# Post-norm attention and LoRA-expert block on 8 cores: the normalised tokens transposed by a DMA per tile

## The chip, the cores and the metric

The kernel runs on one Trainium2 chip, on 8 cores, with one launch. Each core computes 1024 of the 8192 tokens and reads the 512 tokens before its own as well; no data pass between cores. The time is device microseconds (us) of the slowest core. A core has TensorE (PE, matrix products), VectorE (DVE), ScalarE (ACT), GpSimd (POOL) and SyncE (SP). SP and POOL start the DMA transfers here; SP's go through the queue that the profile calls q1 (hardware_dynamic), POOL's, which also turn float32 into bfloat16 on the way, through q0 (software_dynamic). Both share the core's 16 DMA engines.

## What is computed

The layer is windowed attention with 32 heads, then a base projection with a mixture of low-rank experts, each followed by a layer norm of the sum with its input:

```python
x = layernorm(x + attention(x, Wq, Wk, Wv, Wo, dog_params, sinks))
x = layernorm(x + ffn(x, weight, lora_A, lora_B, router_w))

def ffn(x):                                 # x: [8192, 2048]
    base = x @ weight.T
    probs = softmax(x @ router_w.T)         # 8 experts
    top2 values, divided by their sum -> w_dense [8192, 8]
    Ax = einsum('nd,erd->ner', x, lora_A)   # rank 16 for each expert
    return base + 2 * einsum('ner,ne,eor->no', Ax, w_dense, lora_B)
```

The first layer norm's result is called y below. The products with `weight`, `router_w` and `lora_A` sum over the 2048 features, so TensorE needs y with the features on the partitions, while the layer norm has the tokens there. y therefore has to be transposed once.

## The kernel before

**Order.** All engines' programs are written out by one Python plan: `put` appends an instruction to its engine's queue, with the semaphores that it waits for. There is no scheduler; each engine runs its queue strictly in order, so an instruction that waits holds up all behind it on that engine. A DMA is one item of SP's or POOL's queue ("Y" and "G" in `put`).

**Stages.** First come 16 pairs of heads with their q, k and v projections (to about 648 us). In that stage many of the probability tiles (128x640 bfloat16) are transposed by DMA already (L510, 164 of them, by SP), the others by TensorE (L516). Then follows the projection with Wo: 8 tiles of 128 tokens (t = 0..7) by 4 column blocks of 512 (oc = 0..3), each group 16 matmuls of 128x512 at L562 into one of 7 PSUM banks. `add_chunk` (L588, L594, VectorE) adds a group to the residual R1[t] and takes its statistics. After a tile's fourth block, `norm1` runs: L600 on VectorE, L602 and L605 on ScalarE (logarithm and exponential that give the reciprocal root), L613 on VectorE, which writes y into R1[t]. The tiles 0 to 3 are normalised before the groups of tiles 4 to 7 begin; then 16 groups (oc outermost, t = 4..7 inside) fill TensorE. After each oc, POOL issues the load of the next block of `weight` (`wt`, 128 rows of 8192 elements, L198) into the place of the Wo block just used.

**The transpose of y.** `y_cast` (L620, ScalarE) turns a tile of y into bfloat16 in one of two buffers YB[t % 2]; it waits until that buffer is free. `y_transpose(t, half)` makes 8 TensorE transposes of 128x128 into the PSUM bank psT (L627), and one ScalarE copy (L631, 128x1024) takes them to AT, the buffer that held the attention's output and that the next products read. Two halves make a tile. In the Wo stage the halves of tiles 0 to 3 stand one behind each of the groups 3 to 10, so that a half costs TensorE time between groups. The halves of tiles 4 to 7 stand among the products of the next stage.

**The last stage.** `router(t)` is 16 matmuls of 128x136 (L644), then a chain of 11 small VectorE instructions (L652 to L665) with one exponential on ScalarE (L658) that gives the tile's weighted low-rank input; `scx_transpose` transposes that on TensorE (L670) into psT and ScalarE copies it (L674). `ffn_main` is 16 matmuls of 128x512 (L681), `ffn_low` adds the low-rank part by one matmul (L689). Then come `add_chunk` again, `norm2` (L600, L602, L605, L704, L711, L715) and the store of the result by SP (L719).

The routers of tiles 0 to 3 stand in one row right behind the last Wo group; those of tiles 4 to 7 stand behind the second, fourth, sixth and eighth of the 10 groups that the code lists in `rest`.

Of the kernel before, what the change touches and what calls it, by code (L numbers as in the profile page):

```python
# [13 lines left out]
DM = 2048  # L14
# [97 lines left out]
def build_program(nc):  # L112
# [497 lines left out]
    def norm1(t):  # L610
        ls = LNS[t]
        rs = ln_scales(t)
        ln_tok[t] = r_tok[t] = put("V", lambda v: v.tensor_scalar(  # L613
            f(R1[t], [1, DM]), f(R1[t], [1, DM]), f(ls + 60, [1, 1]), f(ls + 64, [1, 1]),
            ALU.subtract, ALU.mult), after=[rs, stat_tok[t]], mark=True)
        if t in (4, 5):
            y_cast(t)

    def y_cast(t):
        yb_tok[t] = put("S", lambda s: s.activation(b(YB[t % 2], [1, DM]), f(R1[t], [1, DM]),  # L620
# [1 line left out]
                        after=[ln_tok[t], yb_free[t % 2], late_tok[0]], mark=True)  # L622
    yt_tok = {}

    def y_transpose(t, half):
        for k in range(8):
            tok = put("T", lambda e, k=k: e.transpose(  # L627
                p(psT, k * 128, [1, 128]), b(YB[t % 2] + (half * 8 + k) * 128, [1, 128]),
                b(IDB, [1, 128])), after=[yb_tok[t], psT_free[0], t_id], mark=(k == 7))
        yb_free[t % 2] = tok  # L630
        yt_tok[t] = psT_free[0] = put("S", lambda s: s.activation(  # L631
            b(AT + half * 8 * 1024 + t * 128, [1024, 8], [1, 128]),
            p(psT, 0, [128, 8], [1, 128]), ACT.Copy), after=[tok], mark=True)
        if half == 1 and t + 2 in ln_tok:
            y_cast(t + 2)

    scx_tok, scx_free = {}, dict.fromkeys(range(4))
    sct_tok = {}
# [255 lines left out]
        t_rep[k] = vop(lambda v, k=k: v.memset(f(RTS[k] + 32, [1, 8]), HUGE), *late)  # L894
    feed.drain()

    y_cast(0)
    y_cast(1)
    idx = 0
    for oc in range(4):  # L900
        for t in range(4, 8):
            for w in wo_group(t, oc):
                pass
            idx += 1
            if 3 <= idx < 11:
                y_transpose((idx - 3) // 2, (idx - 3) % 2)
        if oc < 3:
            wt_tok[oc + 1] = load_cast(WT[oc + 1], wt_in, (oc + 1) * 128, NI * 512, 8192,
                                       after=[wo_done[oc]])
# [12 lines left out]
    held.append((1, 1) + ffn_main(1, 1))  # L922
    for h in held[2:]:
        ffn_low(*h)
    y_transpose(4, 0)
    rest = [(t, oc) for oc in range(1, 4) for t in range(4)][2:]
    for idx, (t, oc) in enumerate(rest):
        ffn_low(t, oc, *ffn_main(t, oc))
        if idx < 7:
            y_transpose(4 + (idx + 1) // 2, (idx + 1) % 2)  # L930
        if idx in (1, 3, 5, 7):
            router(4 + idx // 2)
        if idx >= 8:
            scx_transpose(idx - 4)
# [75 lines left out]
```

How the kernel before makes its waits and increments, by code:

```python
            def run(eng):  # L70
                for fn, waits, signal in items:
                    for s, v in waits:
                        eng.wait_ge(sems[s], v)
                    ins = fn(eng)
                    if signal is not None:
                        ins.then_inc(sems[signal[0]], signal[1])
# [870 lines left out]
    def finish_all(y):  # L947
        ins = None
        for s in DMA_RING["Y"]:
            if plan.value[s]:
                ins = y.wait_ge(sems[s], plan.value[s])
        return ins
```

## Time and profile before

| | us |
|---|---|
| median of 3 runs | 874.34 |
| their range | 873.76 to 876.27 |
| profiled execution, its slowest core (2), which is its span | 876.8 |
| other cores of that execution | 868.7 to 871.9 |
| TensorE busy, share of the span | 814.2 (93%) |
| VectorE busy | 492.1 (56%) |
| ScalarE busy | 453.1 (52%) |
| chain that ended last, share on TensorE | 80% |

The profile is that of one execution. The page gives busy times of the engines and the 40 slices of the span; the chain that ended last, followed back from the last instruction; and the groups of instructions by line. The trace behind it answers more closely: the timeline of one engine in a stretch with what ended each idle time, the busy times in chosen stretches, and the DMA queues in a stretch. Times in these views count from the start of core 2's span unless another core is named. On the page the granted clock of TensorE is at nine tenths or more of its full speed (2.4 GHz) in nearly all of the slices.

### The profile page before, as it was taken

Reading aid. Unit: us, or ns where it says so; the run is one execution under the profiler, and the core shown is the slowest. Engines: PE = TensorE matmul, PEld = TensorE weight load, DVE = VectorE, ACT = ScalarE, POOL = GpSimd, SP = SyncE. Lnnn points to the kernel's source line nnn. Section 1 sums busy time; section 2 is a strip of 40 time slices with the busy share of each in tenths; the row PEclk is TensorE's granted clock in tenths of the full one; section 3 lists DMA queues with packets and bytes.
Section 4 is the critical chain, followed back from the end, with each engine's and each line's share of the span. In section 5 each row is a group of like instructions: output and inputs, shape, how many; then the busy total and the mean of one; then the engine's idle time right before and its main releaser. Section 6 shows DMA issues by size and latency. Waiting matters only on the chain.

```text
span 876.8 us, 17337 instructions; the slowest of 8 cores (868.7 to 876.8 us)
## 1 busy us (share of the span) xinstructions
PE 814.2 (93%) x5556; PEld 462.1 (53%) x5637; DVE 492.1 (56%) x1276; ACT 453.1 (52%) x993; POOL 123.9 (14%) x233
## 2 busy tenths in 40 slices
PE   3599999979999999999999999998799999998995
PEld 1345565656656647656556566563344445454443
DVE  2026666646666666666666666656565436546443
ACT  2145676746767667676777676765400512134101
POOL 7001302302122031030130114002000000000000
PEclk9889999999999999999999999999799999999998
DMA  9999999797697697797898869739939465003212
GB/s 125 161 168 146 90 137 140 84 141 112 86 173 115 88 158 93 129 151 97 129 114 130 139 130 175 118 74 166 191 84 220 106 121 97 1 1 145 96 49 96
DMA packets 150857, 104.72 MB, mean 119 GB/s; under 512 B 115024, under 2 KB 138576, under 8 KB 149232
## 3 DMA queue, kind: packets, MB, share of 16 engines
q0 software_dynamic: 32544, 53.52, 41.0%
q1 hardware_dynamic: 118224, 50.08, 33.0%
q8 instruction: 47, 0.77, 0.4%
q14 instruction: 42, 0.34, 0.2%
HBM read 117.53 MB, written 8.49 MB: 144 GB/s over the span
## 4 chain that ended last, share of the span: by engine, by line
PE 80%; DMA 6%; DVE 4%; issue 4%; ACT 3%; POOL 1%; SPq 1%; DVEq 0%; ACTq 0%; POOLq 0%
PE psS L379 11%; PE psS L681 10%; PE psS L410 9%; PE psP L410 8%; PE psS L562 8%; PE psP L392 8%; PE psP L379 6%; PE psS L447 5%; PE psT L542 4%; DMA sb<-xt 4%; PE psT L516 4%; PE psS L392 3%; PE psP L562 2%; DMA sb<-sb 2%; ACT sb L492 1%
## 5 line engine op out<-in xcount | busy, mean ns | idle before, releaser
L462 DVE CUSTOM_DVE_ANT_0 sb<-psS,sb 128x640 f32<-128x640 f32 x256 | 218.7, 882 | 170.5 <-PE psS L447 141.4
L492 ACT ACTIVATE sb<-sb 128x641 bf16<-128x641 f32 x256 | 212.3, 830 | 114.9 <-DVE sb L462 107.5
L379 PE MATMUL psS<-sb 128*128 128x512 bf16 x480 | 115.6, 383 | 3.0 <-DMA sb<-wk 1.5
L681 PE MATMUL psS<-sb 128*128 128x512 bf16 (+1 forms) x437 | 98.3, 375 | 0.6
L504 DVE TENSOR_SCALAR sb<-sb 128x640 bf16<-128x640 bf16 x256 | 88.8, 388 | 14.1 <-DVE sb L500 0.5
L410 PE MATMUL psP<-sb 128*128 128x256 bf16 x736 | 86.9, 273 | 0.1
L562 PE MATMUL psS<-sb 128*128 128x512 bf16 x376 | 86.4, 379 | 0.5
L410 PE MATMUL psS<-sb 128*128 128x256 bf16 x736 | 85.4, 273 | 0.0
L392 PE MATMUL psP<-sb 128*128 128x512 bf16 x347 | 81.1, 379 | 2.1 <-issue 1.4
L338 ACT ACTIVATE sb<-sb 128x512 f32<-128x512 f32 (+2 forms) x192 | 76.2, 470 | 6.4 <-DMA sb<-gscr 6.4
L379 PE MATMUL psP<-sb 128*128 128x512 bf16 x257 | 64.7, 387 | 15.2 <-DMA sb<-xt 14.7
L588 DVE TENSOR_TENSOR sb<-psS,sb 128x512 f32<-128x512 f32 (+1 forms) x56 | 38.2, 683 | 70.3 <-PE psS L689 32.8
L410 PEld LDWEIGHTS psS<-sb 128*128 128x128 bf16 x736 | 71.6, 98 | 11.5
L410 PEld LDWEIGHTS psP<-sb 128*128 128x128 bf16 x736 | 69.7, 98 | 14.2 <-issue 6.5
L379 PEld LDWEIGHTS psS<-sb 128*128 128x128 bf16 x496 | 47.7, 99 | 52.7 <-issue 4.7
L532 DVE COPY sb<-psT 128x640 bf16<-128x640 bf16 x84 | 41.1, 489 | 52.4 <-PE psT L516 52.4
L681 PEld LDWEIGHTS psS<-sb 128*128 128x128 bf16 x448 | 43.2, 98 | 48.2
L198 POOL DMA_DIRECT2D sb<-wk x58 | 31.3, 570 | 223.4 <-PE psS L379 166.7
L562 PEld LDWEIGHTS psS<-sb 128*128 128x128 bf16 x386 | 37.0, 98 | 41.6
L392 PEld LDWEIGHTS psP<-sb 128*128 128x128 bf16 x368 | 34.0, 98 | 43.6 <-issue 6.1
L602 ACT ACTIVATE sb<-sb 128x1 f32<-128x1 f32 x16 | 4.7, 292 | 101.1 <-DVE sb L600 101.1
L516 PE MATMUL psT<-sb 128*128 128x128 bf16 x460 | 41.0, 220 | 11.5 <-DVE sb L504 8.8
(111 smaller groups left out, 816.8 us busy)
## 6 DMA issues: line engine op xcount, KB each, us to landing
sb<-gscr SPq DMA_DIRECT2D x32, 320.0 KB, 9.4
sb<-wt POOLq DMA_DIRECT2D x4, 2048.0 KB, 14.8
sb<-wv POOLq DMA_DIRECT2D x56, 128.0 KB, 7.8
sb<-wk POOLq DMA_DIRECT2D x56, 128.0 KB, 9.9
sb<-wq POOLq DMA_DIRECT2D x56, 128.0 KB, 10.1
y<-sb SPq DMA_DIRECT2D x14, 512.0 KB, 3.3
sb<-xt POOLq DMA_DIRECT2D x12, 512.0 KB, 39.7
sb<-wo POOLq DMA_DIRECT2D x12, 512.0 KB, 23.1
```

Of the source, the lines that this page charges most:

```text
L338: tok = put("S", lambda e, dst=dst, src=src, fn=fn, bias=bias: e.activation(dst, src, fn, bias=bias), after=after + [bias_tok[pr, hh], t_f ...
L379: tok = put("T", lambda t, i=i: t.matmul(bank_ap(bank, [1, 512]), b(WK[pr % 2] + i * 128, [1, 128]), b(XT[blk] + i * 512, [1, 512]), start ...
L392: tok = put("T", lambda t, i=i: t.matmul(bank_ap(bank, [1, 512]), b(WQ[pr % 2] + i * 128, [1, 128]), b(XT[blk + 1] + i * 512, [1, 512]), s ...
L410: tok = put("T", lambda t, i=i, half=half, blk=blk, part=part: t.matmul(p(tens, off + 256 * half, [1, 256]), b(XT[blk] + i * 512 + part * ...
L447: tok = put("T", lambda t, hh=hh, base=base, c0=c0, w=w, tile=tile: t.matmul(p(psS[hh], base + c0, [1, w]), b(QT[pr % 2] + tile * 128, [1, ...
L462: tok = put("V", lambda v: v.tensor_tensor_reduce(out=f(SX[hh], [1, 640]), in0=p(psS[hh], T1 if c % 2 else T0, [1, 640]), in1=f(table, [1, ...
L492: e_tok[u, hh] = put("S", lambda s: s.activation(b(pslot(u, hh), [1, 641]), f(SX[hh], [1, 641]), ACT.Exp, bias=f(st + 4 * hh + 2, [1, 1]), ...
L504: norm_tok[u, hh] = put("V", lambda v, hh=hh, pb=pb: v.tensor_scalar_mul(b(pb, [1, 640]), b(pb, [1, 640]), f(st + 12 + 2 * hh, [1, 1])), a ...
L516: tr_tok[u, hh] = put("T", lambda t, k=k: t.transpose(p(psT, k * 128, [1, 128]), b(pslot(u, hh) + k * 128, [1, 128]), b(IDB, [1, 128])), a ...
L532: tok = put("V", lambda v: v.tensor_copy(dst, src), after=after, mark=True)
L562: return put("T", lambda e: e.matmul(bank_ap(bank, [1, 512]), b(AT + i * 1024 + t * 128, [1, 128]), b(WO[oc] + i * 512, [1, 512]), start=f ...
L681: put("T", lambda e, i=i: e.matmul(bank_ap(bank, [1, w]), b(AT + i * 1024 + t * 128, [1, 128]), b(WT[oc] + i * 512 + c0, [1, w]), start=(i ...
```

## The change

The TensorE transposes of y (L627) and the ScalarE copies out of PSUM (L631) are gone. `y_transpose(t)` is now one item of SP's queue: a DMA transpose of the whole tile, 128x2048 bfloat16, from YB[t % 2] to AT, in 16 blocks of 128x128. It waits for the tile's cast. What waited for the ScalarE copy now waits for the landing of this DMA: the routers and `ffn_main` of the tile, and the cast of tile t + 2, which writes the same YB buffer. The casts and the DMAs of tiles 0 to 3 are queued together before the 16 Wo groups, those of tiles 4 and 5 in `norm1`, and those of tiles 6 and 7 together behind the first six groups of the last stage.

```diff
         if t in (4, 5):
             y_cast(t)
+            y_transpose(t)
...
-    def y_transpose(t, half):
-        for k in range(8):
-            tok = put("T", lambda e, k=k: e.transpose(
-                p(psT, k * 128, [1, 128]), b(YB[t % 2] + (half * 8 + k) * 128, [1, 128]),
-                b(IDB, [1, 128])), after=[yb_tok[t], psT_free[0], t_id], mark=(k == 7))
-        yb_free[t % 2] = tok
-        yt_tok[t] = psT_free[0] = put("S", lambda s: s.activation(
-            b(AT + half * 8 * 1024 + t * 128, [1024, 8], [1, 128]),
-            p(psT, 0, [128, 8], [1, 128]), ACT.Copy), after=[tok], mark=True)
-        if half == 1 and t + 2 in ln_tok:
-            y_cast(t + 2)
+    def y_transpose(t):
+        yt_tok[t] = yb_free[t % 2] = put("Y", lambda y: y.dma_start_transpose(
+            out=b(AT + t * 128, [1024, 16], [1, 128]), in_=b(YB[t % 2], [1, DM])),
+            after=[yb_tok[t]], dma=True)
...
-    y_cast(0)
-    y_cast(1)
-    idx = 0
+    for t in range(4):
+        y_cast(t)
+        y_transpose(t)
     for oc in range(4):
         for t in range(4, 8):
             for w in wo_group(t, oc):
                 pass
-            idx += 1
-            if 3 <= idx < 11:
-                y_transpose((idx - 3) // 2, (idx - 3) % 2)
...
-    y_transpose(4, 0)
+    for t in (6, 7):
+        y_cast(t)
+        y_transpose(t)
     rest = [(t, oc) for oc in range(1, 4) for t in range(4)][2:]
     for idx, (t, oc) in enumerate(rest):
         ffn_low(t, oc, *ffn_main(t, oc))
-        if idx < 7:
-            y_transpose(4 + (idx + 1) // 2, (idx + 1) % 2)
```

TensorE's queue in the Wo stage, before: the tail of the 16 groups for tiles 4 to 7, with transposes (L627) between them.

```order
666 L627 MATMUL psT<-sb 128x128 x8
667 L562 MATMUL psS<-sb 128x512 x16
668 L627 MATMUL psT<-sb 128x128 x8
669 L562 MATMUL psS<-sb 128x512 x64
670 L562 MATMUL psP<-sb 128x512 x16
671 L562 MATMUL psS<-sb 128x512 x16
672 L644 MATMUL psS<-sb 128x136 x64
```

The changed kernel has only the L562 groups up to the routers there; the routers (L644) stand at L638 of its file. Eight rows of eight L627 are gone from this stage, and eight more from the last one.

ScalarE's queue around the casts, before, with the semaphores that each instruction waits for. L620 is the cast, L631 the copy out of psT; sT is TensorE's semaphore, sV VectorE's.

```order
548 L620 ACTIVATE sb<-sb 128x2048 x2
549 L631 ACTIVATE sb<-psT 128x8x128 [waits sT] x2
550 L620 ACTIVATE sb<-sb 128x2048
551 L631 ACTIVATE sb<-psT 128x8x128 [waits sT] x2
552 L620 ACTIVATE sb<-sb 128x2048 [waits sV]
553 L631 ACTIVATE sb<-psT 128x8x128 [waits sT] x4
554 L602 ACTIVATE sb<-sb 128x1 [waits sV]
555 L605 ACTIVATE sb<-sb 128x1 [waits sS]
556 L620 ACTIVATE sb<-sb 128x2048 [waits sV]
```

And after: the cast is L621; dY12 to dY15 are the landings of the DMA transposes of tiles 0 to 3.

```order
548 L621 ACTIVATE sb<-sb 128x2048 x2
549 L621 ACTIVATE sb<-sb 128x2048 [waits dY12]
550 L621 ACTIVATE sb<-sb 128x2048 [waits sV,dY13]
551 L602 ACTIVATE sb<-sb 128x1 [waits sV]
552 L605 ACTIVATE sb<-sb 128x1 [waits sS]
553 L621 ACTIVATE sb<-sb 128x2048 [waits sV,dY14]
554 L602 ACTIVATE sb<-sb 128x1 [waits sV]
555 L605 ACTIVATE sb<-sb 128x1 [waits sS]
556 L621 ACTIVATE sb<-sb 128x2048 [waits sV,dY15]
557 L602 ACTIVATE sb<-sb 128x1 [waits sV]
558 L605 ACTIVATE sb<-sb 128x1 [waits sS]
559 L602 ACTIVATE sb<-sb 128x1 [waits sV]
```

The casts of tiles 2 to 5 now wait for DMA landings, and the logarithms and exponentials (L602, L605) of tiles 6 and 7 stand behind the cast that waits for dY15. On SP's queue the eight DMA transposes stand between the loads of the residual and the stores of the result:

```order
194 L737 DMA sb<-xr 128x2048 [waits dY11]
195 L627 DMA_TRANSPOSE sb<-sb 128x16x128 [waits sS,dY12]
196 L627 DMA_TRANSPOSE sb<-sb 128x16x128 [waits sS,dY13]
...
202 L627 DMA_TRANSPOSE sb<-sb 128x16x128 [waits sS,dY19]
203 L713 DMA y<-sb 128x1024 [waits sV,dY20]
```

These rows are of the changed kernel (its L627 is the DMA); before, the stores followed the loads directly.

## Rows read from the trace of the kernel before

**Rows 1.** Spans of the cores, with the mean granted TensorE clock
```profile
core 1: 871.9 us, clock 0.988
core 2: 876.8 us, clock 0.981
```

**Rows 2.** Core 2: stretch and length, each engine's busy time (instructions), granted clock, DMA share, GB/s
```profile
683.30:693.30 10.00, 9.95 (x59) 5.03 (x59) 4.16 (x6) 3.79 (x4) 0.54 (x1) 1.00 0.00 0
693.30:704.50 11.20, 11.15 (x71) 5.80 (x70) 4.15 (x6) 5.46 (x5) 0.00 (x0) 1.00 0.95 189
704.50:708.00 3.50, 3.45 (x23) 1.85 (x23) 1.39 (x2) 1.02 (x1) 0.53 (x1) 1.00 0.01 2
...
720.80:723.50 2.70, 2.70 (x15) 1.19 (x13) 1.39 (x2) 0.00 (x0) 0.53 (x1) 1.00 0.04 6
723.50:735.60 12.10, 12.05 (x65) 5.86 (x65) 7.70 (x12) 5.09 (x8) 0.00 (x0) 1.00 0.91 173
```

**Rows 3.** Groups by line, 640 to 877 us: busy us, mean ns | idle before
```profile
L627 PE MATMUL psT<-sb 128*128 128x128 bf16 x128 | 9.8, 219 | 0.0
```

**Rows 4.** Chain that ended last, 660 to 880 us: start us, us, what
```profile
686.62 0.45 PE psT L627 x8
...
713.92 0.45 PE psT L627 x8
...
793.45 0.45 PE psT L627 x8
```

**Rows 5.** TensorE in order: start us, us, what, xcount [idle before <-releaser]
```profile
798.85 1.11 PE L644 MATMUL psS<-sb 128*128 128x136 bf16 x16 [1.29 <-ACT sb L631]
...
808.17 0.22 PE L670 MATMUL psT<-sb 128*128 128x128 bf16 x1 [0.82 <-ACT sb L674]
```

**Rows 6.** VectorE in order, same columns
```profile
797.67 0.69 DVE L588 TENSOR_TENSOR sb<-psS,sb 128x512 f32<-128x512 f32 x1 [0.60 <-PE psS L689]
...
803.73 0.69 DVE L588 TENSOR_TENSOR sb<-psS,sb 128x512 f32<-128x512 f32 x1
```

**Rows 7.** ScalarE in order, same columns
```profile
680.14 3.69 ACT L620 ACTIVATE sb<-sb 128x2048 bf16<-128x2048 f32 x2
...
728.92 1.91 ACT L620 ACTIVATE sb<-sb 128x2048 bf16<-128x2048 f32 x1 [1.55 <-DVE sb L613]
...
732.85 1.91 ACT L620 ACTIVATE sb<-sb 128x2048 bf16<-128x2048 f32 x1 [1.55 <-DVE sb L613]
...
749.41 0.26 ACT L674 ACTIVATE sb<-psT 128x128 bf16<-128x128 bf16 x1
...
807.77 0.26 ACT L674 ACTIVATE sb<-psT 128x128 bf16<-128x128 bf16 x1
```

**Rows 8.** The DMA transposes of L510: issue ns min/median/max; us to landing
```profile
L510 SPq DMA_TRANSPOSE sb<-sb x164: 1198/1207/8882, 85.5 to 589.2; - x164
...
DMA to landing us min/median/max: 2.4/4.4/17.7
```

**Rows 9.** DMA queues while transposes alone are queued, 148.1 to 150.1 us
```profile
q1 hardware_dynamic: 1931, 0.47, 122.8%
```

**Rows 10.** DMA queues while transposes meet an 8 KB-row load, 587 to 592 us
```profile
q0 software_dynamic: 120, 0.97, 69.7%
q1 hardware_dynamic: 2, 0.00, 0.0%
```

**Rows 11.** Core 1: gaps between the weight loads, columns of rows 2
```profile
702.10:704.20 2.10, 2.10 (x12) 0.97 (x10) 0.69 (x1) 0.70 (x1) 0.26 (x1) 1.00 0.00 0
...
717.10:719.50 2.40, 2.40 (x13) 1.10 (x12) 0.78 (x2) 0.00 (x0) 0.42 (x1) 1.00 0.07 14
```

**Rows 12.** GpSimd in order: its issues of the weight loads
```profile
691.12 0.54 POOL L198 DMA_DIRECT2D sb<-wt  x1 [40.33 <-PE psT L627]
706.72 0.53 POOL L198 DMA_DIRECT2D sb<-wt  x1 [15.06 <-PE psT L627]
721.88 0.53 POOL L198 DMA_DIRECT2D sb<-wt  x1 [14.63 <-PE psS L562]
```

## The prediction

> **What bounds the kernel now.** I read the spans of the cores first [rows 1]: core 2 ended last at 876.8 us, 4.9 us behind core 1, so its trace sets the time. Its last 200 us are the part that the change touches. The busy times of chosen stretches [rows 2] show TensorE busy in all but 0.05 us of each, at a granted clock of 1.00: in the Wo stage the end is set by how much TensorE has to do. The DMA share there goes up and down: 0.00 for ten microseconds after the first casts, then 0.95 while a block of `weight` is loaded, 0.01 and 0.04 in the gaps between loads. The timelines of TensorE, VectorE and ScalarE [rows 5 to 7] show the two places where TensorE waits for a chain through the other engines: the scx transposes behind the routers of tiles 0 to 3, and the ones behind router 7.
>
> **What is removed.** 128 transposes [rows 3] leave TensorE. The duration of one, 219 ns, is no price, since they overlap; the price is what they take on the chain that ended last: 0.45 us for eight [rows 4]. There are 16 such pieces on it, eight from 686.62 to 713.92 us in the Wo stage and eight from 761.79 to 793.45 us in the last one. Half of the gain is 8 x 0.45 = 3.6 us by the end of the Wo groups, the other half 3.6 us by the group before router 7. Sum: 7.2 us. The 16 copies of ScalarE go as well; that engine is mostly idle there, so only the one that TensorE waits for could be worth something (next part).
>
> **The wait in front of router 7.** TensorE stood 1.29 us before router 7, for the last copy [rows 5]. It goes, but I give it nothing. Behind it stands the scx transpose of 808.17 us, which waited for the ScalarE copy of 807.77 us [rows 7], which stands behind tile 2's norm2, and that behind a row of VectorE work without a hole from 797.67 us on: the group before router 7, its norm2, router 7's chain, then the add of 803.73 us [rows 6]. That row is started by the end of the group before router 7 (the 0.60 us idle, ended by L689). So 808.17 us moves by what that group's end moves, 3.6 + 3.6 us, and TensorE arrives earlier still and waits some 2.2 us there instead of 1.29 and 0.82 at two places. What lies behind is TensorE's own work and moves as a whole.
>
> **Does the other waiting chain follow?** The routers' VectorE chains of tiles 0 to 3 start after tile 7's norm1 and end in the ScalarE copy of 749.41 us [rows 7]; TensorE waits for that copy. The chain begins with the last groups of the Wo stage, which stand behind all eight halves [rows 4], so it moves by 3.6 us too, if nothing new stands in it. What is new is in ScalarE's queue: the casts of tiles 2 to 5 wait for DMA landings. Nothing is queued behind the casts of tiles 2 and 3 that is due before 725 us. The cast of tile 5 is different. It started at 732.85 us [rows 7], so it is due at 732.85 - 3.6 = 729.3 us, it now waits for the DMA of tile 3, and the norm1 of tiles 6 and 7 stand behind it, and behind those on VectorE the routers' chains. If tile 3's DMA lands at X, the copy of 749.41 comes 16.6 us after X (the distance of these two rows), and **the change is -7.2 + max(0, X - 729.3) us**. It breaks even at X = 736.5 us. SP's other work does not matter: between the residual's loads and the first store near 797 us its queue is empty.
>
> **What the new DMA costs.** The trace has no 128x2048 transpose, only 128x640 ones [rows 8]. Issue takes 1.20 us undisturbed, landing 2.4 us at best, 4.4 us in the median, 17.7 us at worst, for 5 blocks; the new one has 16, 3.2 times as many. Bounds: below, 2.4 us plus 11 further blocks at the backlogged rate. Where several are queued and nothing else runs, 1931 packets pass in 2.0 us [rows 9], so 128 packets (a block) take 0.13 us, and a tile 2.4 + 1.5 = 3.9 us. Above, 3.2 x 17.7 = 57 us. I take 3.2 x 1.20 = 3.8 us of issue, under which the packets run, and the 1.2 us that landing takes beyond issue at best: 5.0 us, since the first two start in the empty stretch of ten microseconds [rows 2]. Step by step on core 2: the casts end at 682.0 and 683.8 us [rows 7]; tile 0's DMA is issued at 682.1 and lands at 687.1; tile 1's, issued at 685.9, lands at 690.9. Cast 2 runs 687.2 to 689.1; its DMA is issued at 689.7 and would move to about 693.5. Cast 3 runs 691.0 to 692.9, and its DMA can start at about 694.
>
> **The collision.** By then the load of `weight` block 1 is on the DMA engines (first packet 0.45 us earlier than 693.3 us [rows 2]). What a transpose gets beside a load with rows of 8 KB has been measured [rows 10]: while that load moved 120 packets, the transpose queue moved 2, and it ran only when the load was done. The `weight` rows are twice as long. So I expect tile 3's DMA, and the last quarter of tile 2's, to stand still until the load ends near 704 us. Then comes a gap [rows 2]. POOL issues the blocks behind the Wo groups [rows 12], which come 0.45, 2.25 (five halves) and 3.6 us earlier; a load itself does not get shorter. The gap of 3.5 us after the first load shrinks to 3.5 - (2.25 - 0.45) = 1.7 us, the one of 2.7 us after the second to 2.7 - (3.6 - 2.25) = 1.35 us. Those 2048 and some 500 packets need 2560 / 1931 x 2.0 = 2.7 us of free engines [rows 9]. Together the gaps are 3.05 us: on core 2 the DMA just lands by about 720 us, nine microseconds before the cast of tile 5 asks. No stall. On core 1 the gaps are 2.1 and 2.4 us [rows 11], less 1.8 and 1.35: 0.3 + 1.05 us, not enough for all engines, and tile 3 may there land after the third load. But core 1 is 4.9 us ahead [rows 1]; even a stall of 5.6 us leaves it at 871.9 - 7.2 + 5.6 = 870.3 us, 0.7 us above core 2's 869.6 us.
>
> The DMAs of tiles 4 and 5 are queued after 727 us and have until the routers of the last stage, 35 us later; those of tiles 6 and 7 are issued near 756 us into idle DMA engines, with over 20 us before their routers. The loads of `weight` gain at most three tiles' packets to share with, some 6 us of engine time in 40, and block 1 is first used near 750 us, so they hide that.
>
> **Forecast.** The profiled execution goes from 876.8 us to 869.6 us. Its span is 2.5 us above the median of the runs, 874.3 us; taking the same 7.2 us off the median gives **867.1 us**. In this case's own range I put 865.9 to 869.5 us, with the starved cores of the last step at its upper end.
>
> **A rule against it.** The Trainium skill, page "VectorE: DVE Perf Modes", section "The three transpose paths", gives 1309 ns for a 128x128 transpose by the DMA crossbar against 390 ns by TensorE, and its rules say to use TensorE where PSUM will do. By that price a tile is an estimated 20.9 us, four in a row end at 682.1 + 83.8 = 765.9 us, and the kernel would be 29 us slower, near 904 us. No row here shows a block at that price when alone: a whole 5-block transpose landed in 2.4 us [rows 8].
>
> **Rivals.** *Starved.* Tile 3's DMA does not finish in the two gaps on core 2 either, because the gaps are not fully usable or tile 2's spills past 693 us as well. It then runs after the third load, which ends at 735.6 - 3.6 = 732.0 us, and lands at X = 733.5 to 734.5 us. The change is -3.0 to -2.0 us: 871.3 to 872.3 us. For it speaks the lack of progress beside a load [rows 10], against it the sum of the gaps, a little larger than the need.
>
> *Wide transposes are slow (slower than before).* If a tile takes more than (736.5 - 682.1) / 4 = 13.6 us and they run one behind the other, ScalarE stands at tile 5's cast past the break-even. 3.2 times the median landing [rows 8] is 14.1 us: X = 682.1 + 56.4 = 738.5 us, +2.0 us, 876.3 us; each further microsecond for a tile costs 4. Against it: that median is of transposes that met q, k and v loads, while here the first two meet nothing.
>
> *More than the sum.* If the waits at router 7 and behind it were not tied to VectorE's row, 1.3 us more would go: 865.8 us. The rows of both engines speak against it [rows 6, 7].
>
> *Not what it says.* The removed time is real only if TensorE is the bound; were the loads of `weight` the bound of the last stage, nothing would move, 874.3 us. The gaps between the loads [rows 2] and TensorE's full stretches speak against that.
>
> **Chances.** Forecast 0.52, starved 0.25, slow wide transposes 0.13, more than the sum 0.06, nothing moves 0.04. A measurement can tell about 0.3% from no change, 2.6 us. Faster than 871.7 us are the forecast, the better cases and half of the starved ones: 0.70. Within 0.3%: the other half, the case in which nothing moves, and a little of the slow one: 0.18. Slower: 0.12. The range leaves out most of the slow case and the edge of the best: 865.5 to 875.0 us.
>
> **What would show it.** Right: no L627 pieces on TensorE's chain, the last Wo group ending 3.6 us earlier, the casts of tiles 4 and 5 with no idle time ended by a DMA, the second scx transpose behind router 7 waiting about 2 us for ScalarE, landing times of the other DMAs of about 5 us, that of tile 3 about 25 us. Starved: one landing of some 40 us, and ScalarE idle 4 to 5 us before tile 5's cast. Slow: landings above 13 us for tiles 0 and 1, in the empty stretch. The prediction would be wrong too if the weight loads moved, or if core 2 is not the last core.

## The result

The changed kernel is slower: a ratio of 1.0535 to the kernel before, with a 95% interval of 1.0502 to 1.0568. The median of all its 5 runs is 934.27 us (920.9 to 981.14) against 874.34 us; the ratio, like every ratio below, is made from undisturbed runs alone, here 920.9 and 922.75 us, while the medians are over all runs. By it the change costs 46.8 us where 7.2 us of gain were forecast, and the time lies far above the range. Four of the five runs lie between 920.9 and 936.26 us, and the core that ends last in them is 5, 1, 0, and 4 together with 5, so what goes wrong is not tied to one core.

| us | before | after |
|---|---|---|
| median of the runs | 874.34 | 934.27 |
| span of the slowest core | 876.8 (core 2) | 919.4 (core 1) |
| spans of the others | 868.7 to 871.9 | 870.8 to 914.4 |
| TensorE busy, slowest core | 814.2 (93%) | 813.6 (88%) |

The first sign is that the cores are no longer alike, where before they lay within some 8 us (868.7 to 876.8 us). Spans and clocks after:

```profile
core 0: 872.8 us, clock 0.980
core 1: 919.4 us, clock 0.959
core 2: 889.9 us, clock 0.972
...
core 6: 870.8 us, clock 0.982
core 7: 914.4 us, clock 0.961
```

Next the DMA transposes of core 1, by line: duration of the issue in ns, then who waited, then the time to landing.

```profile
L627 SPq DMA_TRANSPOSE sb<-sb x8: 1360/2256/56618, 676.6 to 807.8; - x8
...
  ACT sb L621: 59.4, 3
  PE psS L638: 43.6, 1
...
DMA to landing us min/median/max: 4.3/4.6/91.5
```

The median landing is 4.6 us; one, tile 3's, issued at 685.8 us, took 91.5. On cores 0 to 7 tile 3's landing is 45.0, 91.5, 61.7, 80.3, 58.4, 65.8, 42.0 and 87.1 us, and the spans follow that order. The three loads of `weight` blocks 1 to 3 became slow with it, in this order 27.9, 58.7 and 64.9 us on core 1. The same line in before and then in after, core 1:

```profile
L198 POOL DMA_DIRECT2D sb<-wt x3: 527/528/532, 686.2 to 717.0; - x3
...
DMA to landing us min/median/max: 15.4/15.6/16.1
```

```profile
L198 POOL DMA_DIRECT2D sb<-wt x3: 527/527/532, 684.8 to 712.4; - x3
...
DMA to landing us min/median/max: 27.9/58.7/64.9
```

What waits is the cast of tile 5, as the prediction's second chain has it, but by 55.5 us and not by none. ScalarE and then TensorE of core 1:

```profile
683.76 1.91 ACT L621 ACTIVATE sb<-sb 128x2048 bf16<-128x2048 f32 x1 [0.55 <-DMA sb<-sb]
...
719.49 1.91 ACT L621 ACTIVATE sb<-sb 128x2048 bf16<-128x2048 f32 x1 [1.60 <-DVE sb L613]
...
777.39 1.91 ACT L621 ACTIVATE sb<-sb 128x2048 bf16<-128x2048 f32 x1 [55.52 <-DMA sb<-sb]
```

```profile
777.56 1.97 PE L638 MATMUL psS<-sb 128*128 128x136 bf16 x16 [43.56 <-DMA sb<-sb]
779.32 4.91 PE L675 MATMUL psS<-sb 128*128 128x512 bf16 x16
```

TensorE, which was busy throughout before [rows 2], waits 43.56 us at router 3 for the same landing; the chain of after holds the wait of the cast as one piece of 53.93 us, from 723.38 us on, of "another core or an unknown queue". The copy for the first scx transpose then starts at 793.94 us, 16.6 us after the landing at 777.3, the distance that the prediction had. Core 1 in stretches (columns of rows 2) shows how the DMA engines spent that time:

```profile
688.00:703.00 15.00, 15.00 (x72) 6.74 (x70) 6.62 (x10) 0.00 (x0) 0.53 (x1) 1.00 1.05 152
703.00:715.00 12.00, 12.00 (x57) 5.48 (x56) 4.18 (x7) 0.00 (x0) 0.53 (x1) 1.00 2.16 34
715.00:730.00 15.00, 12.26 (x78) 6.34 (x75) 7.46 (x11) 2.80 (x5) 0.00 (x0) 1.00 0.53 38
730.00:748.00 18.00, 2.45 (x20) 2.17 (x20) 0.00 (x0) 0.00 (x0) 0.00 (x0) 0.52 0.95 140
748.00:767.00 19.00, 0.00 (x0) 0.00 (x0) 0.00 (x0) 0.00 (x0) 0.00 (x0) 0.50 1.34 47
```

Beside block 1's load 152 GB/s pass. From 703 us on, when block 2's load is under way and tile 3's transpose too, 34 GB/s are left although the share of time that packets took is at its highest: the packets are long because they stand, not because they carry much. This is called "locked" below. The low rate comes back from 748 us on (47 and 33 GB/s), and it is what puts the landing off. The granted clock falls to half, 1.2 GHz, once TensorE stands, and the first group after it takes 4.91 us instead of 3.62.

The hold-up seems to reach the code as well. On five cores TensorE also stands in the middle of the routers, before the wait at router 3, for 1.21 (core 0) to 12.24 us (core 3), and the timeline names only "issue" as what ended that. On core 3 it goes on at 741.49 us, and the one packet of the queue that the profile calls q8 instruction in that stretch passes between 739 and 740 us. In the kernel before, the same routers of core 3 run without a hole. That this is a late fetch of instructions is likely and not shown; it costs nothing here, since the landing that router 3 waits for comes later still.

### The profile page after: what moved, and what is told of

It is laid out like the page before. It is cut to its first block, busy times and chain, and to the rows that moved or that the text cites. A ratio compares the mean times of both kernels' runs of the same rounds, so it can differ in the third digit from the quotient of the medians.

```text
span 919.4 us, 17151 instructions; the slowest of 8 cores (870.8 to 919.4 us)
## 1 busy us (share of the span) xinstructions
PE 813.6 (88%) x5509; PEld 455.0 (49%) x5509; DVE 492.0 (54%) x1276; ACT 437.2 (48%) x977; POOL 123.6 (13%) x233
## 4 chain that ended last, share of the span: by engine, by line
PE 78%; another core or an unknown queue 6%; DVE 5%; DMA 4%; issue 3%; ACT 3%; DVEq 0%; SPq 0%; ACTq 0%
PE psS L379 11%; PE psS L675 9%; PE psS L410 8%; PE psP L392 8%; PE psP L410 8%; PE psS L562 8%; PE psP L379 6%; PE psS L447 5%; PE psT L542 4%; PE psT L516 3%; PE psS L392 3%; PE psP L562 2%; DMA sb<-gscr 2%; PE psP L675 1%
## 5 line engine op out<-in xcount | busy, mean ns | idle before, releaser
L379 PE MATMUL psS<-sb 128*128 128x512 bf16 x496 | 119.1, 383 | 1.0 <-DMA sb<-wk 0.8
L675 PE MATMUL psS<-sb 128*128 128x512 bf16 (+1 forms) x448 | 102.5, 383 | 0.0
L562 PE MATMUL psS<-sb 128*128 128x512 bf16 x386 | 86.3, 379 | 0.0
L392 PE MATMUL psP<-sb 128*128 128x512 bf16 x368 | 83.7, 380 | 0.0
L379 PE MATMUL psP<-sb 128*128 128x512 bf16 x272 | 66.4, 385 | 17.9 <-DMA sb<-xt 17.9
L410 PEld LDWEIGHTS psP<-sb 128*128 128x128 bf16 x736 | 69.5, 98 | 13.8 <-issue 6.3
L602 ACT ACTIVATE sb<-sb 128x1 f32<-128x1 f32 x16 | 4.7, 293 | 121.2 <-DVE sb L600 121.2
L562 PEld LDWEIGHTS psS<-sb 128*128 128x128 bf16 x386 | 37.4, 98 | 43.2
L638 PE MATMUL psS<-sb 128*128 128x136 bf16 x112 | 9.6, 254 | 47.9 <-DMA sb<-sb 43.6
```

The costliest lines, as they stand in the source:

```text
L379: tok = put("T", lambda t, i=i: t.matmul(bank_ap(bank, [1, 512]), b(WK[pr % 2] + i * 128, [1, 128]), b(XT[blk] + i * 512, [1, 512]), start ...
L392: tok = put("T", lambda t, i=i: t.matmul(bank_ap(bank, [1, 512]), b(WQ[pr % 2] + i * 128, [1, 128]), b(XT[blk + 1] + i * 512, [1, 512]), s ...
L410: tok = put("T", lambda t, i=i, half=half, blk=blk, part=part: t.matmul(p(tens, off + 256 * half, [1, 256]), b(XT[blk] + i * 512 + part * ...
L562: return put("T", lambda e: e.matmul(bank_ap(bank, [1, 512]), b(AT + i * 1024 + t * 128, [1, 128]), b(WO[oc] + i * 512, [1, 512]), start=f ...
L675: put("T", lambda e, i=i: e.matmul(bank_ap(bank, [1, w]), b(AT + i * 1024 + t * 128, [1, 128]), b(WT[oc] + i * 512 + c0, [1, w]), start=(i ...
```

## Experiments

### Does the change pay without the collision?

f1_loads_wait lets block 1's load wait until tile 3's DMA has landed, so that the four transposes run alone.

```diff
             wt_tok[oc + 1] = load_cast(WT[oc + 1], wt_in, (oc + 1) * 128, NI * 512, 8192,
-                                       after=[wo_done[oc]])
+                                       after=[wo_done[oc], yt_tok.get({0: 3, 2: 5}.get(oc))])
```

(The second entry does nothing: when the line for block 3 is written out, tile 5's DMA is not yet in the plan.)

> The changed kernel, with one order added: the load of weight block 1 also waits for the DMA transpose of tile 3, that of block 3 for the DMA transpose of tile 5. Theory A (collision: a DMA transpose and a weight load with rows of 16 KB take turns packet by packet on the DMA engines and hold each other up): tile 3's transpose now has the engines to itself and lands within 4 to 5 us of its issue instead of 45 to 91 us, no load takes over 15 us, ScalarE does not stand before the cast of tile 5, and the kernel is faster than before, at 866 to 869 us. Theory B (a DMA transpose in 16 blocks is slow in itself, or the waits of ScalarE on DMA landings cost the time wherever the loads lie): over 900 us as the changed kernel.

Measured: 867.76 us (the kernel before 873.37 on the same chip), ratio 0.9927, interval 0.9905 to 0.9949. The eight transposes of core 7:

```profile
L627 SPq DMA_TRANSPOSE sb<-sb x8: 1360/2138/11103, 675.7 to 751.3; - x8
...
  ACT sb L621: 4.4, 2
...
DMA to landing us min/median/max: 4.3/4.5/13.2
```

Tiles 2 and 3 land 4.5 and 4.4 us after issue. The longest, 13.2 us, is tile 4's, which meets block 3's load near its end. The loads, now closer together, overlap and take 13.5 to 22.9 us over the eight cores, not at most 15 as expected; nobody waits for them. The gain by the ratio is 6.4 us against 7.2 in the sum. So the sum was about right, and it is the meeting of transposes and loads that made the result.

### Which side of the collision, and where?

f2_four_buffers gives the casts four buffers instead of two, so that no cast of tiles 0 to 3 waits for a landing and tile 3's DMA is issued earlier against block 1's load.

```diff
+    YB += [RTS[1] + 128, RTS[1] + 128 + 2048]
...
-        yb_tok[t] = put("S", lambda s: s.activation(b(YB[t % 2], [1, DM]), f(R1[t], [1, DM]),
+        yb_tok[t] = put("S", lambda s: s.activation(b(YB[t % 4], [1, DM]), f(R1[t], [1, DM]),
```

> The changed kernel with four YB buffers instead of two, so that the casts of tiles 0 to 3 wait for no landing and the four DMA transposes are queued together from 682 us on core 2; the loads keep their places. Theory A (collision): four transposes at 2.6 us each are done by about 693 us, when the first weight load starts; tile 3's lands within 12 us; tile 4's still meets the third load, and lands late, but its cast buffer is wanted by nobody and its router comes 35 us later: 867 to 870 us. If even a short overlap at the end of tile 3's transpose makes both stand, 870 to 900 us. Theory B (transposes slow in themselves): over 890 us.

Measured: 908.04 us, ratio 1.0362 (1.0307 to 1.0417). It splits the cores: four end at 862.1 to 865.3 us and four at 896.7 to 906.5 us. The landings on core 0, then on core 1:

```profile
DMA to landing us min/median/max: 4.4/5.0/19.8
```

```profile
DMA to landing us min/median/max: 4.5/5.0/80.6
```

On the four good cores tile 3's transpose lands after 8.6 to 22.0 us and the loads take 13.4 to 16.0 us; on the four others it lands after 74.4 to 88.0 us, and each of the three loads, block 1's too, takes 34.0 to 65.8 us. The start does not tell the two kinds apart. On the good cores tile 3's DMA is issued 0.6 to 1.4 us ahead of block 1's load, on the bad ones 0.7 to 1.3 us. Nor is it enough that the transpose is still under way when a load begins. On core 0, a good one, it lands at 703.8 us while block 2's load, issued at 698.4, is running, and from 701 to 704 us the two queues take turns there:

```profile
q0 software_dynamic: 32, 0.52, 81.7%
q1 hardware_dynamic: 32, 0.00, 1.5%
```

So the same program, with nearly the same start, ends 40 us apart: it is not a slow transfer but a meeting that goes well or badly.

g1_idle_one and g2_idle_two take y out of it: the kernel before, with one or two 128x2048 DMA transposes that nobody reads, issued behind the fifth Wo group, while block 1's load runs.

```diff
+            if idx == 5:
+                for j in range(2):
+                    put("Y", lambda y, j=j: y.dma_start_transpose(
+                        out=b(SPARE + 2048 * j, [128, 16], [1, 128]), in_=b(ART, [1, DM])),
+                        after=[wo_done[oc], art_tok[0]], dma=True)
```

> The kernel before, with its TensorE transposes, and one DMA transpose of 128x2048 more (from the router's weights to a spare area that nobody reads), issued behind the fifth Wo group, in the middle of the load of weight block 1 (rows of 16 KB). It measures the meeting alone, with no reader. Theory A2 (a transpose that meets one load ends in the gap behind it; only when the gap is too short and the next load comes in do the two hold each other up): it waits until the load ends, about 10 us, and lands within 14 us, the load takes 12 to 15 us, the time stays at 873 to 877 us. Theory A1 (any meeting holds both up for long): it lands after 25 us or more and the load takes over 20 us.

> As the run with one idle transpose, but two issued together. The gap of about 3.5 us behind the load has room for one and a half. Theory A2: the first lands within 14 us, the second is caught by the load of block 2; it takes over 30 us, and that load, 12 us before, takes over 25 us although nobody waits for the transpose. The kernel's time stays within 1% of 874 us unless block 2 or 3 comes too late for its products. If sharing were by turns of packets alone, the second would land some 20 us after the first and no load would be longer than 16 us.

Measured: 871.66 and 872.77 us, one run each, where the kernel before has 870.92 to 873.06 us on the same chip: no change. One idle transpose landed in 13.8 us on core 0, with the load beside it, and the three loads landed in 13.6 to 15.1 us; over the eight cores it took 13.8 to 21.3 us and no load more than 17.2. Of two, the second ran into block 2's load on every core, and on four cores (0, 2, 3 and 5) a load grew, to 24.8 to 38.9 us. Core 5, first the idle transposes, then the loads of blocks 2 and 3:

```profile
L908 SPq DMA_TRANSPOSE sb<-sb x2: 12725/13760/14795, 686.7 to 699.5; - x2
...
DMA to landing us min/median/max: 21.6/34.0/46.4
```

```profile
L199 POOL DMA_DIRECT2D sb<-wt x2: 527/528/530, 698.5 to 713.6; - x2
...
DMA to landing us min/median/max: 17.3/28.1/38.9
```

A load of 38.9 us and a transpose of 46.4 us, with no engine waiting for either: the hold-up is within the DMA engines and needs no reader. On cores 1, 4, 6 and 7 the second landed after 8.9 to 18.3 us, and no load took more than 18.1 us. In g1 the one transpose of core 4 is under way from 686.9 to 708.3 us, across the start of block 2's load (issued at 698.7), and that load takes 17.2 us. So a wide transpose that meets the start of a load can be locked with it, and is not always.

### Is it the size of the packets, or the transposing?

The next kernels have no DMA transpose at all. Their base, n1_all_on_pe, makes also the attention's transposes on TensorE (`by_dma` returns False).

> A base for the three runs that follow, without any DMA transpose: in the attention stage all probability tiles are transposed by TensorE (L516) instead of 164 of them by DMA; the stage of Wo and the last stage are those of the kernel before, y transposed by TensorE. 164 x 5 transposes more on TensorE at about 0.06 us each on its chain, plus the copies on VectorE: an estimated 46 us or more over the kernel before, 920 to 990 us. Only the end of the trace and the distance to the other three runs matter. The loads of `weight` take 12 to 15 us here, as before.

Measured: 1019.19 us, ratio 1.1681; its loads of blocks 1 to 3 land in 15.2 to 15.5 us on core 0. (The estimate of 920 to 990 us was too low; only the end of the trace is used.)

n2_idle_pieces adds two plain DMAs of the same size and in the same pieces of 256 bytes, without transposing. n3_change_pieces is the change with such a plain DMA for each tile: it moves y but does not transpose it, so the last stage multiplies other numbers.

```diff
-        yt_tok[t] = yb_free[t % 2] = put("Y", lambda y: y.dma_start_transpose(
+        yt_tok[t] = yb_free[t % 2] = put("Y", lambda y: y.dma_start(
             out=b(AT + t * 128, [1024, 16], [1, 128]), in_=b(YB[t % 2], [1, DM])),
```

> The base without DMA transposes, plus two plain DMAs from SP that nobody reads, issued beside the load of block 1 where the run with two idle 128x2048 transposes had these: 128x2048 each, written in 2048 pieces of 256 bytes, so the same bytes and the same size of packet, but nothing is transposed. Theory that the packets' size and number do it (small packets that take turns with 16 KB ones, whatever they carry): a DMA that is still under way when the next load begins keeps that load at 25 us or more, and itself takes 20 us or more, as with the idle transposes. Theory that it needs the transposing (a transpose whose blocks the engines must finish together): the loads stay at 12 to 16 us, the plain ones end with or shortly after the load beside which they started.

> The changed kernel on the base without DMA transposes: each of the eight DMAs for y is a plain DMA of the same 128x2048 in 2048 pieces of 256 bytes to the same places, which moves y without transposing its blocks (so the last stage multiplies other numbers; its work is the same). Waits and queues are those of the change. If the size and number of packets does it, tile 3's DMA lands 45 to 90 us after its issue and the time is 30 to 50 us above the base. If it needs the transposing, tile 3's lands by 705 us of the kernel before's clock (with block 1's load), no load is over 16 us, and the time is 6 to 8 us under the base, as in the version whose block 1 load waited.

Measured: 1018.92 us (one run) and 1019.36 us. Core 7 of n3 ends at 1016.0 us, the others at 1005.4 to 1011.4 us, so only it loses what the change wins. There, tile 3's plain DMA was still under way when two further loads began: first the line of the DMAs of tiles 1 to 3, then the three loads.

```profile
L619 SPq DMA_DIRECT2D sb<-sb x3: 593/594/594, 824.5 to 832.2; - x3
...
DMA to landing us min/median/max: 4.2/5.5/43.4
```

```profile
L198 POOL DMA_DIRECT2D sb<-wt x3: 527/528/532, 831.2 to 858.8; - x3
...
DMA to landing us min/median/max: 16.7/17.1/17.8
```

The plain DMA is starved, 43.4 us, and the cast of tile 5 waits 7.28 us for it, but no load is longer than 17.8 us. On six of the other cores tile 3's DMA also runs beside two loads and lands after 29.1 to 30.4 us, and no load of the eight cores is over 17.8 us, where the change's own DMAs made loads of 25.6 us or more on every core. In n2 the loads of core 7 land in 16.1 to 16.3 us, and none of any core is over 17.7. So the size and number of the pieces are not enough: plain packets of the same size lose time themselves and cost the load little. What is left is the transposing, or what goes with it. One difference remains open: this base has no DMA transposes in the attention stage either, and the change with its own DMA transposes was not run on it. The queues show how the two kinds behave. From 850 to 861 us in n3, then in after from 690 to 700 us (beside one load) and from 703 to 715 us (the next load has begun); packets, MB, share:

```profile
q0 software_dynamic: 101, 1.65, 90.5%
q1 hardware_dynamic: 100, 0.03, 1.8%
```

```profile
q0 software_dynamic: 96, 1.57, 93.7%
q1 hardware_dynamic: 96, 0.02, 1.8%
```

```profile
q0 software_dynamic: 23, 0.34, 125.7%
q1 hardware_dynamic: 244, 0.06, 90.0%
```

Beside a load the two queues take turns, one packet for one, plain or transposing, at the load's pace; the first stretch is itself beside a second load, block 2's. Only in the third stretch does it break: 23 load packets in 12 us, and packets of 256 bytes fill 90% of the engines' time. Why the DMA engines hold each other up there is not shown by any record.

### The length of a turn, and the width of a DMA

f3_rows_2048 and f4_rows_512 load the blocks 1 to 3 in four or sixteen DMAs, with rows of 4 KB or 1 KB instead of 16 KB, the transposes as in the change.

```diff
-            wt_tok[oc + 1] = load_cast(WT[oc + 1], wt_in, (oc + 1) * 128, NI * 512, 8192,
-                                       after=[wo_done[oc]])
+            wt_tok[oc + 1] = [load_cast(WT[oc + 1] + j, wt_in, (oc + 1) * 128, NI * 512, 512,
+                                        after=[wo_done[oc]], c0=j)
+                              for j in range(0, 8192, 512)]
```

> The changed kernel, with the loads of weight blocks 1 to 3 cut into four DMAs of 2048 columns each (rows of 4 KB in place of 16 KB), issued at the same point. Theory A with turns packet by packet: the price of a turn is the packet of the other queue, 0.32 us instead of 1.23 us, for 128 packets per engine some 40 us if it meets loads throughout and less where the load ends: tile 3 lands after 15 to 40 us, the kernel comes to 866 to 885 us. If the row size does not matter (the two streams hold each other up by their mere presence): over 900 us.

> As the run with rows of 4 KB, but sixteen DMAs of 512 columns for a block (rows of 1 KB, those of the q, k and v loads of the attention stage). Theory A with turns: 0.1 us for a turn, 128 turns are 12 to 20 us, tile 3 lands by 712 us and nobody waits for it: 866 to 870 us, provided that the weight loads themselves, now slower, still end before their first use near 750 us. If the row size does not matter: over 900 us.

Measured: 884.58 us (ratio 1.0107, 1.0068 to 1.0145) and 868.19 us (0.993, 0.9903 to 0.9956). The landings of f3 (core 2) and of f4 (core 0):

```profile
DMA to landing us min/median/max: 4.3/5.0/54.5
```

```profile
DMA to landing us min/median/max: 4.3/4.7/16.6
```

The turns fit this. From 690 to 700 us f4's core 0 passes 1556 packets of the transposes beside 1624 of the load, f3's core 2 336 beside 427, after's core 1 96 beside 96: the shorter the load's rows, the more turns in the same time. With rows of 1 KB tile 3 lands after 15.6 to 19.3 us on all cores, about when block 1's last load does. With 4 KB rows it lands after 19.2 to 24.8 us on three cores and is locked on five, 47.9 to 55.2 us, with loads of up to 39.4 us.

g4_quarters cuts each tile's transpose into four of 128x512.

```diff
+        toks = [put("Y", lambda y, j=j: y.dma_start_transpose(
+            out=b(AT + j * 4 * 1024 + t * 128, [1024, 4], [1, 128]),
+            in_=b(YB[t % 2] + j * 512, [1, 512])),
+            after=[yb_tok[t]], dma=True) for j in range(4)]
```

> The changed kernel with each tile transposed by four DMAs of 128x512 in place of one of 128x2048. If the width of one DMA is what makes tile 3's transpose slow, the time falls below 890 us; by theory A the same packets meet the same loads, and the time stays above 900 us.

Measured: 876.28 us, a single run, some 4 us above the kernel before. A quarter that meets a load lands with its end (16.9 us at most on core 6), the others in 2.4 us, and the loads stay at 15.9 to 16.2 us. The same data meet the same loads, so the expectation that the same packets would keep the time above 900 us has failed. Quarters too are under way when a load begins: on core 6 one is issued at 688.0 us and lands at 702.7, across the start of block 2's load (issued at 698.1). So the width of one DMA matters, though why is open. The casts wait, 16.89 us for tile 3 and 9.81 us for tile 5, which is the starved rival, not the lock. The kernel before with idle quarters was not run, so their effect on the loads without a reader is not shown.

g3_tiles_3_4_on_pe leaves the tiles 3 and 4, whose DMAs would meet the loads, to TensorE.

> The changed kernel, with only tiles 3 and 4, those whose DMA meets a load, transposed by TensorE and copied by ScalarE as before; tiles 0 to 2 and 5 to 7 go by DMA. Theory A: the loss is gone, and the gain is 12 of the 16 pieces of 0.45 us, 5.4 us of the 7.2: 867 to 870 us. If tile 2's DMA still overlaps the first load by its end, 870 to 890 us on the slowest core. If the DMA transposes cost elsewhere: over 890 us.

Measured: 868.84 us, ratio 0.9957 (0.9935 to 0.998). Without those two the change pays again: 3.8 us by the ratio, where f1's is 6.4; the four pieces left on TensorE are 1.8 us of the difference.

### Where the rest of the 7.2 us is

n4_change_none is n3 without any DMA for y (the products read the attention's output instead), so it prices the removed TensorE work alone.

```diff
-        yt_tok[t] = yb_free[t % 2] = put("Y", lambda y: y.dma_start(
-            out=b(AT + t * 128, [1024, 16], [1, 128]), in_=b(YB[t % 2], [1, DM])),
-            after=[yb_tok[t]], dma=True)
+        yt_tok[t] = yb_free[t % 2] = yb_tok[t]
```

> The same, but nothing moves y at all: the eight DMAs are left out, what waited for them waits for the cast, and the last stage multiplies the attention's output instead of y (its work is the same). It prices the removed TensorE transposes with no DMA anywhere: by the prediction's sum 16 pieces of 0.45 us, 7.2 us under the base (with the waits tied to VectorE's row as the prediction has it). If the wait before router 7 counts as well, 8.5 us. If the pieces are hidden by something else, 0 to 4 us.

Measured: 1013.82 us, 5.4 us under the base. Its core 6 behind router 7:

```profile
941.88 0.22 PE L654 MATMUL psT<-sb 128*128 128x128 bf16 x1 [2.27 <-ACT sb L658]
942.00 5.30 PE L665 MATMUL psS<-sb 128*128 128x512 bf16 x16
```

The wait is the forecast "some 2.2 us". Behind it comes what was not forecast: the group takes 5.30 us instead of 3.62. The stretches of the wait and of that group:

```profile
939.50:941.80 2.30, 0.11 (x1) 0.00 (x0) 1.62 (x4) 1.79 (x4) 0.00 (x0) 1.00 0.00 0
942.00:947.20 5.20, 5.20 (x19) 2.06 (x19) 1.51 (x4) 1.91 (x4) 0.00 (x0) 0.67 0.80 311
```

The granted clock is 0.67 of 2.4 GHz over the group, so part of it ran at 1.2 GHz, after 2.27 us without work. Six of eight cores show it here, and six in f1. In the base there are three shorter waits, 1.3 us before router 7 and 0.83 and 0.34 us behind it, and no longer group. The sum is then -7.2 - 1.3 - 0.83 - 0.34 + 2.27 + 1.68 = -5.7 us, against 5.4 measured.

n6_none_scx_early and n5_none_routers_early try to take the wait away, by scx transposes or by routers one group earlier.

```diff
-        if idx >= 8:
-            scx_transpose(idx - 4)
+        if idx >= 7:
+            scx_transpose(idx - 3)
...
-        scx_transpose(6 + oc)
+        if oc:
+            scx_transpose(7)
```

```diff
-        if idx in (1, 3, 5, 7):
+        if idx in (0, 2, 4, 6):
```

> The version in which nothing moves y (1013.8 us), with the scx transposes of tiles 4 to 6 one group earlier, so that ScalarE's copy of tile 4's stands ahead of tile 2's norm2 and not behind it. Theory that the wait of 2.25 us behind router 7 comes from that place in ScalarE's and VectorE's order and that it also costs the clock: both the 2.25 us and the 1.68 us by which the next group is longer on six cores go, 1009.9 us. Rival, the wait is VectorE's whole backlog and moves to the next scx transpose: 1013 to 1014 us. Rival, the longer group has nothing to do with the wait: 1011.6 us, a group of 5.3 us still there.

> The version in which nothing moves y (1013.8 us), with the routers of tiles 4 to 7 one group earlier (behind the first, third, fifth and seventh of the groups in `rest`) and the scx transposes where they were. It moves router 7's chain of VectorE a group away from the copy that is waited for. If the wait of 2.25 us is that chain's length in VectorE's row, it shrinks to under 0.5 us and the time is 1010 to 1011 us; if it is norm2 of tile 2 alone, which stays where it is, the wait stays at 1.5 to 2.3 us and the time at 1013 to 1014 us.

Measured: 1012.13 and 1013.51 us, on another chip than n4 (the kernel before differs by 0.2 us between the two). Core 0 of n6:

```profile
936.30 0.22 PE L654 MATMUL psT<-sb 128*128 128x128 bf16 x1 [0.34 <-ACT sb L658]
936.42 3.61 PE L665 MATMUL psS<-sb 128*128 128x512 bf16 x16
...
941.88 0.22 PE L654 MATMUL psT<-sb 128*128 128x128 bf16 x1 [1.63 <-ACT sb L658]
941.93 3.61 PE L665 MATMUL psS<-sb 128*128 128x512 bf16 x15
```

The wait is not gone but in two parts, 1.97 us together: this fits VectorE's backlog, as [rows 6] had it. Yet 1.7 us are won on n4, since on none of the eight cores is the group behind a shorter wait longer than 3.62 us (0.3 us of wait and 1.68 us of clock would be 2.0). In n5 the wait is 2.02 us in one piece, and seven of eight cores have the longer group again.

## Why the prediction was wrong, step by step

**The removed work, 7.2 us: right.** The Wo stage's half can be read at POOL: from block 1's issue to block 3's it is 27.6 us in after, 30.76 before [rows 12], 3.2 us less, which is seven pieces, and 0.45 us lie ahead of block 1. The last stage's half is shown only by the sum above, which comes out at 5.7 us against 5.4 measured with all sixteen pieces in it.

**Router 7, nothing gained and 2.2 us of wait: right in mechanism, short by a term.** The wait was 2.25 us on all cores of f1. The prediction took TensorE's time behind it as moving "as a whole"; on six cores of eight it lengthens by 1.68 us, the clock's part.

**The second chain, break-even at X = 736.5 us: right.** The stall is at tile 5's cast and router 3, and the loss follows the landing. It is the value of X that was wrong. On core 1 the cast was due at 723.38 us, where the chain's piece of 53.93 us begins; -7.2 + 53.93 = 46.7 us, and the core's span grew by 47.5 (871.9 [rows 1] to 919.4). On core 2, for which the forecast was made, tile 3's DMA landed at X = 747.9 us; the formula gives 11.4 us more and the span grew by 13.1 (876.8 to 889.9).

**The DMA alone, 5.0 us: right.** The landings' median is 4.4 to 5.0 us on the eight cores, and tiles 0 to 2 of core 1 took 4.3 to 4.6 us. The price of 1309 ns for one 128x128 transpose by DMA (the Trainium skill, page "VectorE: DVE Perf Modes", section "The three transpose paths"), taken for each of 16 blocks, is not borne out: the 16 blocks of a tile landed together in 4.3 us. The rival of slow wide transposes, 13.6 us or more for a tile by itself, falls too.

**The collision: this is the step that failed**, in two of its sentences. First, tile 3's DMA was to "stand still until the load ends near 704", from one row in which 120 packets of a load stood against 2 [rows 10]. It stands only at first: from 688 to 690 us, on core 1, block 1's load passes 16 packets and the transpose none, and from 690 to 700 us they take turns, 96 against 96. The Trainium skill, page "DMA: Bandwidth & Descriptors", section "Queues, rings and completion order", states that each engine goes round the queues that have work, packet by packet. The trace agrees as far as turns go; whether the profile's packet is the one that the page means, no run here shows. The row of before was 3.5 us at the start of a meeting and did not show the rule.

Second, and decisive, "a load itself does not get shorter", and the loads were to gain "some 6 us of engine time in 40" and to "hide that": the transfer was priced by its packets, and the term for what it does to the loads that it meets was nearly nothing. On core 1 the loads grew from 15.4 to 16.1 us to 27.9, 58.7 and 64.9 us, and tile 3's landing came after 91.5 us instead of some 25. For a plain DMA of the same pieces (n3) the step would have held about as forecast: seven cores land tile 3 in 16.7 to 30.4 us with no stall at tile 5's cast, and core 7, with 43.4 us and a stall of 7.28 us, is the starved rival. What the prediction had no term for is the lock of a wide DMA transpose with the loads.

**The slowest core.** The prediction had "core 1 is 4.9 us ahead", so its smaller gaps were to be harmless. Against a stall of 54 us a lead of 4.9 us is small, and core 1 became the last core of the profiled execution; it ended 5.0 us after core 7. In the other runs other cores ended last, so the size of the gaps in the trace of before does not tell which core it is.

Left open: what in the DMA engines makes a transpose and a starting load hold each other up. The runs show where it was seen (a DMA transpose of 128x2048 that meets loads of 16 KB or 4 KB rows) and where not (no such meeting, rows of 1 KB, 128x512 at a time, plain pieces), but neither its cause nor what decides in one meeting: in the changed kernel all eight cores were locked, in f2, with two idle transposes and with 4 KB rows four or five of eight, with one idle transpose none. Widths between 128x512 and 128x2048 were not run, nor was a kernel in which f1's order stands with earlier routers.

## What to carry to other kernels

Moving a small transpose off the bound engine to DMA pays what its pieces take on that engine's chain, but only if no wide DMA transpose is still under way when a large load starts: let the load wait for it (868 against 921 us here), or give the load short rows. Such a meeting does not go wrong each time, so one good core or one good run says little; look at the landings of all cores. Price a new transfer not by its own time alone but by what it does to those it meets. And a wait that is lengthened past what the kernel had before may cost the clock of the group behind it too.

## What the runs showed of the hardware

- A DMA transpose of 128x2048 bfloat16 within SBUF lands in 4.3 to 5.2 us alone, and in 13.8 to 21.3 us over eight cores beside loads of 16 KB rows when it is not locked (g1).
- Two queues share the DMA engines one packet for one, once both move: 96 and 96 in 10 us, the one with 16 KB, the other with 256 bytes a packet.
- When a wide transpose and the next load are locked, the rate falls from 152 to 34 GB/s (after, core 1). With plain pieces of the same size beside a second load it stays at 154 GB/s (n3, core 7, 850 to 861 us).
- SP stood 56.6 us in the issue of one DMA transpose (the largest duration in the row of L627, core 1), and every later item of its queue with it.
- After waits of 2.02 to 2.27 us the next group ran partly at 1.2 GHz in 19 of 24 cases (f1, n4, n5: eight cores each); after the waits of 1.63 us on all eight cores of n6 it did not.
